# The stage between two graph layers, rebuilt: inverse sums, centred weights, branch and maxima

## The diff under test

The inverse sums of blocks 0 to 2 are now made inside layer 0's loop, each while the next block runs: SyncE moves a block's sums out and back, VectorE inverts them, SyncE brings them back broadcast to all rows (`z_wide`), and GpSimd multiplies `agg` in place. The last block's are done in the same way within the stage, VectorE's part ahead of chunk 3. The selection matmuls and `agg_n` are gone. The fuse weights are centred over the features in the setup, so that the projected values have mean zero; the bias is added through row 16 of the weights, where `agg` times its inverse is 1; a second copy of the weights, scaled by `ln_g`, is projected beside the first, so that a chunk's matmuls have 256 columns instead of 128. ScalarE takes the squares from PSUM, and one VectorE operation a tile scales and shifts the second copy. The loops over the chunks are unrolled, the branch for values out of range stands behind the stage instead of ahead of it (where it is taken, the stage is run again), and both maxima over partitions are made by a transposing matmul, a VectorE reduction and, for the scores, a broadcasting matmul. `x` is loaded into `adj_in`. Between layer-1 blocks the zeroing of the sums moves from the start of a block to the end of the one before.

```diff
@@ GpSimd
+            def over_z(ib):
+                pool.wait_ge(z_inv_in, ib * (H * 16) + H * 16)
+                for g in range(NG):
+                    cols = agg[:, g, bass.ds(ib * IB, IB)]
+                    nc.gpsimd.tensor_tensor(cols, cols, z_wide[:, g, :], ALU.mult).then_inc(agg_n_ready, 1)
...
+            with pool.Fori(1, NB) as ib:
+                with pool.Fori(0, PAIRS // 2 - 1) as jj:
+                    two_pairs(ib, jj)
+                over_z(ib - 1)
+                two_pairs(ib, PAIRS // 2 - 1)
...
-            nc.gpsimd.partition_all_reduce(out_of_range[:, 0, 1:2], out_of_range[:, 0, 0:1], P, RMAX).then_inc(any_bad_ready[0], 1)
...
-            nc.gpsimd.partition_all_reduce(score_top[:, 1:2], score_top[:, 0:1], P, RMAX).then_inc(score_top_ready, 1)
@@ TensorE
+            def projected(m, c):
...
+                if c >= 2:
+                    pe.wait_ge(y_normed[m], (c - 1) * TC)
+                for t in range(TC):
+                    for g in range(NG):
+                        last = nc.tensor.matmul(ps[:, 4 + c % 2 * 2 + t // 2, t % 2 * (2 * F):t % 2 * (2 * F) + 2 * F],
+                                                agg[:, g, c * CH + t * P:c * CH + (t + 1) * P], fuse_c[:, g, :],
+                                                start=g == 0, stop=g == NG - 1, skip_group_check=True)
+                last.then_inc(y_mm[m], 1)
...
+            for c in range(FIRST):
+                projected(0, c)
             for n in range(8):
                 gather(NB * PAIRS - 1, 1, n, False, True)
+            for c in range(FIRST, NC):
+                projected(0, c)
...
-                for g in range(NG):
-                    last = nc.tensor.matmul(ps[:, g, :], sel_sb[:, :], agg[:, g, bass.ds(c * CH, CH)], start=True, stop=True)
-                last.then_inc(spread_mm, 1)
...
+            nc.tensor.matmul(ps[0:1, 4, 0:P], score_top[:, 0:1], ident_sb[:, :], start=True, stop=True).then_inc(score_rows_mm, 1)
+            pe.wait_ge(score_top_ready, 1)
+            nc.tensor.matmul(ps[:, 5, 0:1], ones[0:1, :], score_top[0:1, 1:2], start=True, stop=True).then_inc(score_top_mm, 1)
@@ ScalarE
+            def middle(m):
+                y_squares(m, 0)
+                for c in range(NC):
+                    if c < NC - 1:
+                        y_squares(m, c + 1)
+                    res_squares(m, c)
+                    if m == 0 and c == 0:
+                        leave(NB - 1, 1)
@@ VectorE
+            with dve.Fori(1, NB) as ib:
+                with dve.Fori(0, 4) as jj:
+                    two_pairs(ib, jj)
+                invert(ib - 1)
+                with dve.Fori(4, PAIRS // 2) as jj:
+                    two_pairs(ib, jj)
...
-                nc.vector.tensor_tensor(agg_n[:, :, 0:CH], agg[:, :, bass.ds(c * CH, CH)], ps[:, 0:NG, :], ALU.mult).then_inc(agg_n_ready, 1)
...
-                nc.vector.tensor_tensor(tiles(chunk(y_all, c)), ps[:, 4, :].rearrange("p (t f) -> p t f", f=F), row(0), ALU.add).then_inc(y_ready, 1)
...
-                nc.vector.tensor_tensor(tiles(y), tiles(y), row(1), ALU.mult).then_inc(res_tick, 1)
...
-                nc.vector.tensor_tensor(tiles(y), tiles(y), row(2), ALU.add).then_inc(res_tick, 1)
...
+            def residual(m, c):
+                dve.wait_ge(y_dev[m], c + 1)
+                nc.vector.reciprocal(ln_stat(0, 2, c), ln_stat(0, 2, c)).then_inc(y_scale[m], 1)
+                dve.wait_ge(y_scale[m], c + 1)
+                for t in range(TC):
+                    nc.vector.scalar_tensor_tensor(out=y_tile(c, t), in0=ps[:, 4 + c % 2 * 2 + t // 2, t % 2 * (2 * F) + F:t % 2 * (2 * F) + 2 * F],
+                                                   scalar=ln_stat(0, 2, c, t), in1=rows_sb[:, 2, :], op0=ALU.mult, op1=ALU.add).then_inc(y_normed[m], 1)
...
+            def middle(m):
+                for c in range(NC):
+                    if m == 0 and c == INVERT:
+                        invert(NB - 1)
+                    if m == 0 and c == CHECK:
+                        check(0, z_sb[:, :], z_tmp)
+                    residual(m, c)
+                    if c >= 1:
+                        res_normalise(m, c - 1)
+                    if m == 0 and c == NC - 1:
+                        any_bad_of(0)
...
+            middle(0)
+            dve.wait_ge(any_bad_ready[0], 1)
+            with nc.vector.If(any_bad(nc.vector, 0) > 0):
+                exact(0)
+                dve.wait_ge(x_again, 16)
+                middle(1)
```

More of the change, by code:

```diff
@@ L51 @@
 CONSTS = 5
-LATER = 5
+LATER = 4
 AHEAD = 4
@@ L57 @@
 FOLDS = 7
+FIRST = 2
+INVERT = 3
+CHECK = 5
 AGG0 = 2
@@ L213, in gnn_kernel @@
         z_inv_in = sem("z_inv_in")
-        spread_mm = sem("spread_mm")
         agg_n_ready = sem("agg_n_ready")
[L216 to L226, removed]
+        fuse_ready = sem("fuse_ready")
+        y_mm = [sem(f"y_mm_{m}") for m in range(2)]
+        y_squared = [sem(f"y_squared_{m}") for m in range(2)]
+        y_dev = [sem(f"y_dev_{m}") for m in range(2)]
+        y_scale = [sem(f"y_scale_{m}") for m in range(2)]
+        y_normed = [sem(f"y_normed_{m}") for m in range(2)]
+        res_ready = [sem(f"res_ready_{m}") for m in range(2)]
+        res_sum = [sem(f"res_sum_{m}") for m in range(2)]
+        res_mean = [sem(f"res_mean_{m}") for m in range(2)]
+        res_squared = [sem(f"res_squared_{m}") for m in range(2)]
+        res_dev = [sem(f"res_dev_{m}") for m in range(2)]
+        res_scale = [sem(f"res_scale_{m}") for m in range(2)]
+        res_normed = [sem(f"res_normed_{m}") for m in range(2)]
+        prod_ready = [sem(f"prod_ready_{m}") for m in range(2)]
+        score_tick = [sem(f"score_tick_{m}") for m in range(2)]
+        score_rows_mm = sem("score_rows_mm")
+        score_top_mm = sem("score_top_mm")
+        mean_tick = {n: sem(f"mean_tick_{n}") for n in (2, 3)}
+        mean_ready = {n: sem(f"mean_ready_{n}") for n in (2, 3)}
+        squares_ready = {n: sem(f"squares_ready_{n}") for n in (2, 3)}
+        deviation_ready = {n: sem(f"deviation_ready_{n}") for n in (2, 3)}
+        scale_tick = {n: sem(f"scale_tick_{n}") for n in (2, 3)}
+        normed = {n: sem(f"normed_{n}") for n in (2, 3)}
         score_max_ready = sem("score_max_ready")
@@ L238, in gnn_kernel @@
         bad_ready = [sem(f"bad_ready_{n}") for n in range(2)]
+        bad_max_mm = [sem(f"bad_max_mm_{n}") for n in range(2)]
         any_bad_ready = [sem(f"any_bad_ready_{n}") for n in range(2)]
@@ L303, in _, with adj_tiles @@
                 sp.dma_start(adj_in[:, r, :], adjT[r * P:(r + 1) * P, :]).then_inc(adj_arrived[r], 16)
-            with sp.Fori(1, STEPS // AHEAD) as kk:
+            def adj_tiles(kk):
                 for r in range(AHEAD):
@@ L308, in _, with z_rows_of, z_leave @@
                     sp.dma_start(adj_in[:, r, :], adjT[bass.ds(kk * (AHEAD * P) + r * P, P), :]).then_inc(adj_arrived[r], 16)
-            for r in range(2):
+            def z_rows_of(v, ib):
+                return v[:, bass.ds(ib * IB, IB)].rearrange("h (a b) -> h a b", b=ZB)
+            def z_leave(ib):
+                for g in range(NG):
+                    sp.wait_ge(agg_ready[g], ib * NH + NH)
+                    sp.dma_start(z_rows[g * HG:(g + 1) * HG, bass.ds(ib * IB, IB)], agg[D:P:HP, g, bass.ds(ib * IB, IB)]).then_inc(z_out, 16)
@@ new lines, in z_back, with z_inv_leave, z_inv_wide @@
+            def z_back(ib):
+                sp.wait_ge(z_out, ib * (NG * 16) + NG * 16)
+                sp.dma_start(z_sb[:, bass.ds(ib * ZB, ZB)], z_rows_of(z_rows, ib)).then_inc(z_in, 16)
+            def z_inv_leave(ib):
+                sp.wait_ge(z_inv_ready, ib + 1)
+                sp.dma_start(z_rows_of(z_inv_rows, ib), z_inv[:, bass.ds(ib * ZB, ZB)]).then_inc(z_inv_out, 16)
+            def z_inv_wide(ib):
+                sp.wait_ge(z_inv_out, ib * 16 + 16)
+                sp.wait_ge(agg_n_ready, ib * NG + NG)
+                for g in range(NG):
+                    for c in range(HG):
+                        sp.dma_start(z_wide[c * HP:(c + 1) * HP, g, :],
+                                     z_inv_rows[g * HG + c:g * HG + c + 1, bass.ds(ib * IB, IB)].partition_broadcast(HP)).then_inc(z_inv_in, 16)
@@ new lines, in _ @@
+            with sp.Fori(1, NT // AHEAD) as kk:
+                adj_tiles(kk)
+            for ib in range(1, NB):
+                kk = ib * (NT // AHEAD)
+                adj_tiles(kk)
+                adj_tiles(kk + 1)
+                z_leave(ib - 1)
+                adj_tiles(kk + 2)
+                z_back(ib - 1)
+                adj_tiles(kk + 3)
+                adj_tiles(kk + 4)
+                z_inv_leave(ib - 1)
+                adj_tiles(kk + 5)
+                z_inv_wide(ib - 1)
+                adj_tiles(kk + 6)
+                adj_tiles(kk + 7)
@@ L319, in _ @@
[L319 to L327, removed]
```

(187 more changed lines are left out.)

118 lines of the change are left out of this document (52 added, 66 removed).

## The program it belongs to

```python
def layer0(x, adj):
    h = (x @ W.T).reshape(n, H, D)
    attn = a_src[:, None, :] + a_dst[None, :, :] + adj[:, :, None] * edge_W + edge_b
    attn = softmax(leaky_relu(where(adj > 0, attn, -inf)), axis=1)
    h_out = einsum('ijh,jhd->ihd', attn, h).reshape(n, H * D)
    y = h_out @ fuse_W.T + fuse_b
    y = (y - mean(y)) * rsqrt(var(y) + eps) * ln_g + ln_b
    return relu(y)

def layer1(x, adj):
    scores = x @ H_v
    logits = where(adj != 0, adj * scores[None, :], lowest)
    weights = softmax(logits, axis=1)            # 0 where a row has no edge
    return weights @ x

x = layernorm(x + layer0(x, adj))
x = layernorm(x + layer1(x, adj))
```

## Baseline

| what | before |
|---|---|
| median of 3 runs | 1783.41 us (1781.85 to 1786.85) |
| profiled execution, its own time | 1788.0 us |
| its span in the profile | 1786.2 us |
| PE busy | 1449.4 us (81%) |
| DVE busy | 1580.5 us (88%) |
| ACT busy | 1499.9 us (84%) |
| POOL busy | 897.1 us (50%) |
| granted TensorE clock, mean | 0.962 |

### One profiled run, no edit

One profiled execution on the slowest core, in us unless ns is written; L12 is line 12 of the kernel. 1 busy time (PEld: TensorE's weight loads), 2 busy tenths in 40 slices (PEclk: granted clock), 3 DMA queues, 4 the chain that ended last, 5 costly groups with the idle time before them and its releaser, 6 DMA issues.

```text
span 1786.2 us, 38950 instructions
## 1 busy us (share of the span) xinstructions
PE 1449.4 (81%) x13334; PEld 624.9 (35%) x13334; DVE 1580.5 (88%) x1609; ACT 1499.9 (84%) x1543; POOL 897.1 (50%) x667
## 2 busy tenths in 40 slices
PE   5888888888888888888888888888888343999886
PEld 3222222222222222222222222222222233989886
DVE  4999999999999999999999999999998286667666
ACT  2999999999999999999999999999999143766775
POOL 4666666666666666666666666666665011000000
PEclk8899999999999999999999999999999676999998
DMA  4111111121111111111111111111110203878664
GB/s 161 48 48 47 47 47 47 51 68 49 47 47 47 47 47 62 58 48 47 47 47 47 57 60 50 47 47 47 47 48 24 59 0 112 294 253 277 230 245 141
DMA packets 45067, 144.73 MB, mean 81 GB/s; under 512 B 5017, under 2 KB 10009, under 8 KB 44953
## 3 DMA queue, kind: packets, MB, share of 16 engines
q1 hardware_dynamic: 44952, 143.89, 24.3%
q10 hardware_dynamic: 64, 0.13, 0.0%
HBM read 141.31 MB, written 2.69 MB: 81 GB/s over the span
## 4 chain that ended last, share of the span: by engine, by line
DVE 38%; PE 33%; issue 22%; DVEq 2%; ACT 2%; DMA 1%; SPq 0%; ACTq 0%; POOL 0%; POOLq 0%
DVE big L841 33%; PE ps L564 11%; PE ps L454 11%; PE ps L461 5%; PE ps L475 5%; DVEq L839 2%; ACT big L697 1%; DVE stat L994 1%; DVE big L1072 1%; ACT big L718 0%; DVE big L1092 0%; DVE big L1004 0%; DVEq L841 0%; PE ps L434 0%; PE ps L426 0%
## 5 line engine op out<-in xcount | busy, mean ns | idle before, releaser
L841 DVE SCALAR_TENSOR_TENSOR big<-ps,low_d,fifth 128x1024 f32<-128x1024 f32 x1024 | 1232.5, 1276 | 33.5 <-PE ps L461 32.1
L618 ACT ACTIVATE big<-big,w_exp 128x1024 f32<-128x1024 f32 x1024 | 1152.0, 1144 | 79.3 <-DVE big L841 54.2
L475 PE MATMUL ps<-big,h_tile 128*32 128x256 f32 x8192 | 631.6, 392 | 3.0 <-ACT big L618 3.0
L461 PE MATMUL ps<-q_rows,pick_sb 24*128 24x512 bf16 x2048 | 399.3, 387 | 169.4 <-DVE big L841 169.4
L360 POOL TENSOR_TENSOR fifth<-fifth,adj_in 128x1024 f32<-128x1024 f32 x130 | 331.0, 2566 | 388.7 <-DVE fifth L762 388.7
L461 PEld LDWEIGHTS ps<-q_rows,pick_sb 24*128 24x128 bf16 x2048 | 96.2, 91 | 644.2 <-DVE big L841 559.4
L475 PEld LDWEIGHTS ps<-big,h_tile 128*32 128x32 f32 x8192 | 176.3, 108 | 230.9 <-issue 192.2
L367 POOL TENSOR_TENSOR rest<-rest 128x1024 bf16<-128x1024 f32 x130 | 246.8, 1898 | 10.2
L564 PE MATMUL ps<-fifth,big 128*128 (+1 forms) x2048 | 238.2, 280 | 14.3 <-DVE big L1072 14.2
L365 POOL TENSOR_TENSOR rest<-adj_in 128x1024 f32<-128x1024 f32 x130 | 245.9, 1892 | 0.0
L564 PEld LDWEIGHTS ps<-fifth,big 128*128 128x128 f32 x2048 | 236.8, 197 | 16.4 <-issue 15.3
(11 more groups left out here) (112 smaller groups left out, 336.6 us busy)
## 6 DMA issues: line engine op xcount, KB each, us to landing
adj_in<-adjT SPq DMA_DIRECT2D x130, 512.0 KB, 3.8
agg<-adjT SPq DMA_DIRECT2D x128, 512.0 KB, 4.5
big<-xT SPq DMA_DIRECT2D x4, 512.0 KB, 5.9
out<-big SPq DMA_DIRECT2D x8, 256.0 KB, 4.7
big<-pick SPq DMA_DIRECT2D x1, 512.0 KB, 7.3
q_rows<-part_dram SPq DMA_DIRECT2D x2, 192.0 KB
rows_sb<-rows SPq DMA_DIRECT2D x1, 256.0 KB, 8.1
part_dram<-big SPq DMA_DIRECT2D x4, 48.0 KB
```

What stands on the lines that cost most here:

```text
L461: last = nc.tensor.matmul(z_ps[:, q, b, :], pick_sb[b * HP:b * HP + QT, h, :], q_rows[b * HP:b * HP + QT, ib * IB + b * HALF:ib * IB + (b ...
L475: last = nc.tensor.matmul(acc[c * HP:(c + 1) * HP, g, b, half * QUART:(half + 1) * QUART], h_tile[:, q, g * HG + c, :], weights[:, q, g * ...
L618: nc.scalar.activation(weights[:, q, h, :], weights[:, q, h, :], ACT.Exp, scale=w_exp[:, h:h + 1]).then_inc(weight_ready, 1)
L841: nc.vector.scalar_tensor_tensor(out=weights[:, q, h, :], in0=z_ps[:, q, :, :].rearrange("p b n -> p (b n)"), scalar=low_d[:, bass.ds((jt ...
```

## Measured

Run time went down by 3.6%.

| what | before | after |
|---|---|---|
| median | 1785.05 us (4 runs) | 1720.36 us (1718.44 to 1721.6, 4 runs) |
| ratio after to before | | 0.9639, 95% interval 0.9619 to 0.9658 |
| profiled execution / its span | 1788.0 / 1786.2 us | 1721.6 / 1719.8 us |
| PE busy | 1449.4 us (81%) | 1424.4 us (83%) |
| DVE busy | 1580.5 us (88%) | 1551.4 us (90%) |

The account below looks back on a forecast made before the run. It took a chain of waits to bound the stage between the layers: 20, 38 and 12 us make 70 us for 130.6 us, about 60 us gained, less 4 us in the loop: 1727 us, between 1713 and 1744 us.

Parts of the forecast that it names:

- Where the change acts the kernel is bound by a chain, not by an engine's throughput: Stage between the last block's sums and layer 1's first exponential: a chain of waits sets its 130.6 us.
- The stage takes 70 us instead of 130.6: Stage from the last block's sums to layer 1's first exponential: 70 us for 130.6 us, a gain of about 60 us.
- the pace of a chunk: Stage's chunks: 6.3 us each, from TensorE's doubled projection at most 6.9 us, or about half where its clock is up.
- the 38 us forecast: Six chunks after chunks 0 and 1, at 6.3 us each: 38 us.
- Chunks 0 and 1 end about 20 us in, and 12 us follow the last: Stage's ends: chunks 0 and 1 around the last sums, 20 us; last normalisation, scores, branch and maximum, 12 us.
- 4 us for the new work in the loop: Layer 0's loop: GpSimd's products, VectorE's reciprocals and the folded weights cost 4 us against the gain.
- The issue gaps around GpSimd's reductions go: Stage: GpSimd's issue gaps, one of 7.52 us at the first product, expected to go with its reductions over partitions.
- Layer 1 stays as it is: Layer 1, after the stage: its time was left unchanged in the forecast.
- Unrolled code may meet an issue gap in each chunk: Eight unrolled chunks: a gap like the 7.52 us in each gives back 60 us, about 1788 us; chance of slower 0.03.

## Review

### Why the prediction was right, and what it missed

The main cause of the 64.7 us is VectorE's time per chunk in the stage between the layers: of the 66.4 us between the two profiled executions, 39.2 us lie in the eight chunks. Five of the passes that it made for each chunk of 512 nodes (over the spread sums, bias, mean, scale, shift) are now in the matmul or in an operation that was there anyway; a chunk fell from 10.1 to 4.83 us, VectorE's busy time in it from 9.0 to 4.6 us, and the eight chunks from 95.7 to 56.5 us. With six passes that nothing waits for put back on VectorE, 3.60 us a chunk, a chunk took 8.43 us and the kernel 32.5 us more, of which the passes are 28.8 us. With only the scale and the shift left out, the kernel before took 10.3 us less. So VectorE's throughput set the pace on both sides. Not all of the shorter chunk is passes: VectorE's idle time in it fell from 1.1 to 0.2 us, about 7 us over eight chunks, and no run separates the unrolled loops from the other parts there.

The second cause is the trip of the inverse sums. With the last sums, it stood ahead of the chunks for 27.7 us; now the inverse sums of three blocks are ready when the loop ends. Made behind the loop again, they cost 30.8 us: 23.4 us are the trip, and the rest comes from putting three blocks through one buffer. By these two runs the second cause weighs nearly as much as the first. That run and the one with added passes needn't add up to the gain, since each changes one part with the rest in place.

Point by point:

- "Where the change acts the kernel is bound by a chain, not by an engine's throughput": this holds for the trip of the inverse sums ahead of the chunks, and fails for the chunks, where VectorE was busy for 36.06 of 40.30 us and passes added or left out moved the time. The forecast also counted one pass too few as removed: it left out the shift.
- "The stage takes 70 us instead of 130.6": right in direction, and it measured 61.0 us. The term that was mis-sized is the pace of a chunk, 6.3 us taken and 4.83 us measured where nothing disturbs it, and it was taken from the wrong engine. The forecast let TensorE's projection set it, at most 6.9 us a chunk with the clock down; that took 30.6 us for eight, 3.8 us a chunk, with the granted clock at 1.00 from 1381 to 1409 us, where the projections follow layer 0's matmuls after 1.7 us of idle time. VectorE, which did set the pace, was put at 5.5 us and measured 4.6 us. That the six later chunks took 35.0 us, near the 38 us forecast, is partly luck: some 5 us of them are VectorE held up by GpSimd's products of the last block, which the forecast didn't have (last section).
- "Chunks 0 and 1 end about 20 us in, and 12 us follow the last": VectorE came to chunk 2 after 16.2 us, and 9.9 us passed from the end of chunk 6's normalisation, which stands beside the work on chunk 7, to layer 1.
- "4 us for the new work in the loop": it cost nothing. The loop ends at 1381.07 us for 1381.12.
- "The issue gaps around GpSimd's reductions go": they do, but the maxima moved alone gave 6.4 us, less than the 12.1 us that the two gaps (7.52 and 4.57 us) add up to. Most of the first gap had been caught up by the next chunk: with it gone, GpSimd's first product came 9.0 us earlier and its second only 3.3 us. The Trainium skill's "GPSIMD Engine Reference" (section "2.1 Instruction dispatch") prices the first call of newly loaded GpSimd code at about 6 us, and the gaps are of that order; no run here shows that loading is what fills them.
- "Layer 1 stays as it is": this step failed. Layer 1 took 277.7 us instead of 274.5 us. The zeroing of its first sums had been moved ahead of the maximum of the scores, so TensorE came to layer 1 out of a pause and spent 6.0 us at half its clock instead of 2.0 us; its first 512 matmuls took 2.0 us longer. The other 1.1 us lie later in layer 1 and stay open. Loading the first tiles earlier changed nothing; with the zeroing put back next to layer 1 the clock was full at once and the first 512 matmuls took 57.44 us instead of 60.38 us. The time of 1717.75 us agrees, but its interval alone doesn't settle it.
- "Unrolled code may meet an issue gap in each chunk": the chunks that nothing disturbs had none, with VectorE idle for 0.2 us in each.

Two steps, 61.0 for 70 us and 0 for 4 us, erred to the slow side by 13 us together, and the 3.2 us of layer 1 to the other, so errors partly cancelled; the medians moved 64.7 us where 56 us were forecast.

### What to carry to other kernels

Where one engine is busy for nine tenths of a stage's pace, count its passes over the data: here those that a matmul could take (centring, a bias, a scale) came off the time almost one for one, and passes put back cost as much. A gap seen once in a software pipeline can cost less than its length, since the next turn catches up; taking it away tells how much. And when work moves ahead of a wait, see what then stands right ahead of the next matmul stage: here TensorE's clock was down for 6.0 us of it instead of 2.0 us.

### What the runs showed of the hardware that was not expected

Some of VectorE's operations on SBUF stand still while GpSimd works on SBUF. When the last block's products came, four `tensor_scalar` of 128x128 took 4.03 us, the four of the chunk before 1.11 us (timelines of VectorE and of GpSimd, kernel after):

```profile
1405.59 1.11 DVE L1177 TENSOR_SCALAR fifth<-big,stat 128x128 f32<-128x128 f32 x4
...
1410.41 4.03 DVE L1177 TENSOR_SCALAR fifth<-big,stat 128x128 f32<-128x128 f32 x4
1414.37 1.37 DVE L1005 TENSOR_SCALAR fifth<-z_sb 128x256 f32<-128x256 f32 x1
```

```profile
1410.66 4.93 POOL L482 TENSOR_TENSOR agg<-agg,z_wide 128x512 f32<-128x512 f32 x4 [2.61 <-DMA z_wide<-z_inv_rows]
```

The check's two passes over 128x256, beside the next products, took 1.37 us each, for 0.23 and 0.43 us in the kernel before. Together that is 5.0 us of VectorE's time (2.9 + 1.1 + 0.9), in the stage where VectorE sets the pace. GpSimd's four products kept 1.23 us each here, but that isn't general, nor is every operation of VectorE held: with six passes a chunk added on VectorE, GpSimd's four products took 6.35 us, the six passes beside them 5.83 us for 3.60, and a reduction of 128x512 its usual 0.69 us (timelines of VectorE and of GpSimd in that run):

```profile
1422.63 0.69 DVE L1169 TENSOR_REDUCE y_sum<-big 128x4 f32<-128x512 f32 x1
...
1423.65 5.83 DVE L1201 TENSOR_TENSOR fifth<-adj_in 128x512 f32<-128x512 f32 x6
```

```profile
1420.78 6.35 POOL L484 TENSOR_TENSOR agg<-agg,z_wide 128x512 f32<-128x512 f32 x4
```

The Trainium skill's "SBUF — State Buffer" (section "SBUF: two separate sides") says that VectorE shares one pair of ports with GpSimd; a VectorE operation needs it in a mode that uses two ports or, against a GpSimd operation that reads SBUF, when it has two SBUF inputs, and the instruction that starts first holds the pair to its end while the other blocks. The trace agrees: VectorE's four operations end about when three of GpSimd's products do. In which mode they ran, no run here shows.
